# Counting one-hots with the edges innermost, and blank records stored between the node loads

## The chip, the cores and the metric

One core of a Trainium2 chip runs the whole program. The metric is the time of one execution on the device in microseconds (us), as the median of three runs. A profile is one further execution, recorded by the hardware profiler; its times count from the start of its span. The engines are called PE (TensorE matmuls), PEld (the load of a matmul's stationary operand), DVE (VectorE), ACT (ScalarE), POOL (GpSimd) and SP (SyncE, which issues DMAs).

## What is computed

A graph of 12,500 nodes with 256 features and 200,000 edges goes through two layers, each added to its input and normalised.

```python
edge_index = jnp.stack([src, dst])
x = layernorm(x + L0(x, edge_index, edge_attr_18, ...))   # attention over each node's edges, 16 heads
x = layernorm(x + L1(x, edge_index, ...))                 # differences along edges, summed at both ends
```

In layer L0 every node gets `qkv = x @ Wqkv + bqkv`; each edge takes q of its source node and k and v of its target, the softmax runs over all edges with the same source, and the weighted v are summed at that source.

## The kernel before

The kernel first sorts the edges by blocks of 128 source nodes (there are NB = 98 blocks), so that later stages can sum with matmuls. Sorted edges are records of REC = 31 words in DRAM. A block's run of records is padded, so the places that no edge fills must hold blank records. The stages run one behind the other, with a barrier between them: `project_and_count`, `place_nodes`, `sort_edges`, `attend`, `finish_attention`, `diffuse`, `finish`.

The change lies in `project_and_count` alone. This stage does three things at once:

- **It projects.** In each of 98 steps g (two to a round of the loop, with buffers h = 0 and 1), SP loads 128 rows of x, PE turns them with two transposes (L264), ACT copies the result to SBUF (L292), PE multiplies by the weights (L281, two fp32 matmuls, and L282 for the bias), and ACT copies q and k, v out of PSUM (L303, L304) and issues their stores (L306, L308).
- **It counts.** The edges are cut into 98 chunks of 128 partitions by CT = 16 edges. For chunk g, DVE compares the node number within its block with 0 to 127 (`hot_p`, L247) and the block number with 0 to 97 (`hot_b`, L249). For each of the 16 edge columns j, PE multiplies `hot_p[:, h, j]` (stationary) by `hot_b[:, h, j]` (moving) and accumulates in `count_ps` (L275). DVE may write a buffer again when the matmuls of two chunks before are done (`counted`); PE waits for both one-hots of its chunk (`hot_ready`).
- **It stores blank records.** One tile `blank` of 56 records to a partition is written to DRAM 30 times (L214), 868 KB each, by SP's queue behind all loads of x. The stage ends when these have landed (L216).

In the order of PE's program a step g is: transposes of step g + 1, the 16 counting matmuls of g, the projection of g. SP's load of step g waits until the transposes of g - 2 are done. ACT's copies of step g wait until the stores of g - 2 have landed (`rows_out`).

The two helpers give an operand a repeated dimension: `spread(ap, n)` repeats each element n times innermost, `over(ap, n)` repeats the whole row n times outermost.

Of the kernel before, what the change touches and what calls it, by code (L numbers as in the profile page):

```python
# [13 lines left out]
BF16 = mybir.dt.bfloat16  # L14
# [4 lines left out]
P = 128  # L19
# [4 lines left out]
NB = -(-N // P)  # L24
# [6 lines left out]
CT = 16  # L31
# [17 lines left out]
BLANK = 56  # L49
# [4 lines left out]
def need(engine, sem, count):  # L54

    if not (isinstance(count, int) and count <= 0):
        engine.wait_ge(sem, count)


def rounds(engine, n, body):  # L60

    body(0)
    with engine.Fori(1, n) as i:
        body(i)
# [55 lines left out]
def spread(ap, n):  # L120

    p, a = ap.shape
    return ap.unsqueeze(2).to_broadcast([p, a, n])


def over(ap, n):

    p, a = ap.shape
    return ap.unsqueeze(1).to_broadcast([p, n, a])


def project_and_count(nc, k, c, x, src, dst, Wqkv, bqkv, e, q_dram, kv_dram, rec_dram, counts):

    w = k.sb("w", [P, 2, DH * 2 + DIM])
# [10 lines left out]
    blank = k.sb("blank", [P, BLANK, REC])  # L145
    scratch = k.sb("scratch", [P, NCH * CT], I32)
    scratch2 = k.sb("scratch2", [P, NCH * CT], I32)
    at_bf = k.sb("at_bf", [P, NCH * CT], BF16)
    of_bf = k.sb("of_bf", [P, NCH * CT], BF16)
    hot_p = k.sb("hot_p", [P, 2, CT, P], BF16)  # L150
    hot_b = k.sb("hot_b", [P, 2, CT, NB], BF16)
    xT_ps = [k.ps(f"xT_ps{h}", [P, DIM]) for h in range(2)]
    qkv_ps = [k.ps(f"qkv_ps{h}", [P, DH * 2 + DIM]) for h in range(2)]
    count_ps = k.ps("count_ps", [P, NB])
# [12 lines left out]
    blanks_out = k.sem("blanks_out")  # L167
    index_step = k.sem("index_step")
    hot_ready = k.sem("hot_ready")
    counted = k.sem("counted")  # L170
    all_counted = k.sem("all_counted")
    BLANKS = ST // BLANK

    with nc.Block() as block:
        @block.gpsimd
        def _(pool):

            nc.gpsimd.memset(e["src"][:, NCH - 1, :], -1).then_inc(padded, 1)
            nc.gpsimd.memset(e["dst"][:, NCH - 1, :], 0).then_inc(padded, 1)
            nc.gpsimd.memset(blank[:, :, :], 0.0).then_inc(padded, 1)  # L180
            pool.wait_ge(padded, 3)
            nc.gpsimd.memset(blank[:, :, LOC:LOC + 1], float(2 * P - 1)).then_inc(padded, 1)
            nc.gpsimd.memset(blank[:, :, DST:DST + 1].bitcast(I32), NB * P - 1).then_inc(padded, 1)

        @block.sync
        def _(sp):
            edges = [(e["src"], src), (e["dst"], dst)]
            sp.dma_start(e["src"][:, 0:FULL, :], src[0:FULL * P * CT].rearrange("(c p j) -> p c j", p=P, j=CT)).then_inc(edges_in, 16)
            sp.wait_ge(padded, 5)
            for to, of in edges:  # L190
                sp.dma_start(to[0:LAST_P, NCH - 1, 0:LAST_T],
                             of[FULL * P * CT:E].rearrange("(p j) -> p j", j=LAST_T)).then_inc(edges_in, 16)
            sp.dma_start(w[:, :, :], Wqkv.rearrange("(a p) n -> p a n", p=P)).then_inc(weights_in, 16)
            sp.dma_start(bias[:, :], bqkv.rearrange("(a n) -> a n", a=1)).then_inc(weights_in, 16)
            sp.dma_start(e["dst"][:, 0:FULL, :], dst[0:FULL * P * CT].rearrange("(c p j) -> p c j", p=P, j=CT)).then_inc(edges_in, 16)

            sp.wait_ge(bias_step, 5)
            for n in range(3):
                sp.dma_start(bias_rows[n:n + 1, :], bias_parts[:, n]).then_inc(bias_placed, 16)

            def load(b, h, i, rows=P):

                need(sp, transposed, 2 * i + h - 1)
                sp.dma_start(xs[0:rows, h, :], x[bass.ds(b * P, rows), :]).then_inc(x_in[h], 16)
            load(0, 0, 0)
            load(1, 1, 0)
            with sp.Fori(1, NB // 2 - 1) as i:
                for h in range(2):
                    load(2 * i + h, h, i)
            load(NB - 2, 0, NB // 2 - 1)  # L210
            load(NB - 1, 1, NB // 2 - 1, NLAST)

            for n in range(BLANKS):
                sp.dma_start(rec_dram[n * P * BLANK:(n + 1) * P * BLANK, :].rearrange("(p r) w -> p r w", p=P),  # L214
                             blank[:, :, :]).then_inc(blanks_out, 16)
            sp.wait_ge(blanks_out, 16 * BLANKS)  # L216
            sp.wait_ge(edges_in, 64)

        @block.vector
        def _(dve):  # L220
            nc.vector.memset(ones_bf[:, :], 1.0).then_inc(bias_step, 1)
            dve.wait_ge(weights_in, 32)
            nc.vector.tensor_copy(bias_parts[:, 0], bias[:, :]).then_inc(bias_step, 1)
            dve.wait_ge(bias_step, 2)
            nc.vector.tensor_tensor(bias_left[:, :], bias[:, :], bias_parts[:, 0], ALU.subtract).then_inc(bias_step, 1)
            dve.wait_ge(bias_step, 3)
            nc.vector.tensor_copy(bias_parts[:, 1], bias_left[:, :]).then_inc(bias_step, 1)
            dve.wait_ge(bias_step, 4)
            nc.vector.tensor_tensor(bias_parts[:, 2], bias_left[:, :], bias_parts[:, 1], ALU.subtract).then_inc(bias_step, 1)
            dve.wait_ge(edges_in, 64)  # L230
            flat = e["src"][:, :, :].rearrange("p c j -> p (c j)")
            nc.vector.tensor_copy(e["src_f"][:, :], flat).then_inc(index_step, 1)
            nc.vector.tensor_scalar(scratch[:, :], flat, P - 1, None, ALU.bitwise_and).then_inc(index_step, 1)
            nc.vector.tensor_scalar(scratch2[:, :], flat, 7, None, ALU.arith_shift_right).then_inc(index_step, 1)
            dve.wait_ge(index_step, 3)
            nc.vector.tensor_copy(at_bf[:, :], scratch[:, :]).then_inc(index_step, 1)
            nc.vector.tensor_copy(of_bf[:, :], scratch2[:, :]).then_inc(index_step, 1)
            nc.vector.tensor_copy(e["at"][:, :], scratch[:, :])
            nc.vector.tensor_copy(e["of"][:, :], scratch2[:, :])
            dve.wait_ge(index_step, 5)  # L240

            def body(i):
                for h in range(2):
                    g = 2 * i + h

                    need(dve, counted, g - 1)
                    nc.vector.tensor_tensor(hot_p[:, h], over(c["row_bf"][:, :], CT),  # L247
                                            spread(at_bf[:, bass.ds(g * CT, CT)], P), ALU.is_equal).then_inc(hot_ready, 1)
                    nc.vector.tensor_tensor(hot_b[:, h], over(c["row_bf"][:, 0:NB], CT),  # L249
                                            spread(of_bf[:, bass.ds(g * CT, CT)], NB), ALU.is_equal).then_inc(hot_ready, 1)  # L250
            rounds(dve, NCH // 2, body)

        @block.tensor
        def _(pe):
            pe.wait_ge(weights_in, 32)
            pe.wait_ge(bias_placed, 48)
            nc.tensor.matmul(count_ps[:, :], c["zeros_bf"][:, :], c["zeros_bf"][:, 0:NB], start=True, stop=False)

            def turn(g, h, i):
                pe.wait_ge(x_in[h], 16 * i + 16)  # L260

                need(pe, xT_copied, g - 1)
                for a in range(2):
                    last = nc.tensor.transpose(xT_ps[h][:, a * P:(a + 1) * P], xs[:, h, a * P:(a + 1) * P], c["ident"][:, :])  # L264
                last.then_inc(transposed, 1)
            turn(0, 0, 0)

            def body(i, last_round):
                for h in range(2):
                    g = 2 * i + h  # L270
                    if not (last_round and h == 1):
                        turn(g + 1, 1 - h, i + h)
                    pe.wait_ge(hot_ready, 2 * g + 2)
                    for j in range(CT):
                        last = nc.tensor.matmul(count_ps[:, :], hot_p[:, h, j], hot_b[:, h, j], start=False, stop=False)  # L275
                    last.then_inc(counted, 1)
                    pe.wait_ge(xT_copied, g + 1)

                    need(pe, kv_copied, g - 1)
                    for a in range(2):  # L280
                        nc.tensor.matmul(qkv_ps[h][:, :], xT[:, h, a * P:(a + 1) * P], w[:, a], start=(a == 0), stop=False)  # L281
                    nc.tensor.matmul(qkv_ps[h][:, :], ones_bf[:, :], bias_rows[:, :], start=False, stop=True).then_inc(projected, 1)  # L282
            rounds_ahead(pe, NB // 2, body)
            nc.tensor.matmul(count_ps[:, :], c["zeros_bf"][:, :], c["zeros_bf"][:, 0:NB], start=False, stop=True).then_inc(all_counted, 1)

# [1485 lines left out]
```

## Time and profile before

| | us |
|---|---|
| median of 3 runs | 8101.79 (8097.73 to 8103.48) |
| the profiled execution's own time | 8129.19 |
| its span, from the first to the last instruction | 8127.5 |
| `project_and_count` in it | from 2.8 to about 469 |

The profile's page gives for every engine its busy time and share of the span: PE 6545.1 us (81%), PEld 4810.6 (59%), DVE 5869.3 (72%), ACT 4240.9 (52%), POOL 4980.8 (61%). These are shares over seven stages with different limits, so the stage that the change touches has to be read by itself.

### The profile page before, as it was taken

What the parts mean: (1) busy time and instruction counts of PE and PEld (TensorE: products, weight loads), DVE (VectorE), ACT (ScalarE), POOL (GpSimd) and SP (SyncE); (2) the same over time, 40 slices, a digit from 0 to 9 for tenths busy, and PEclk for the clock granted to TensorE, in tenths of its full rate; (3) what the DMA queues carried; (4) which work ended last, traced back from release to release, by engine and by line L of the source; (5) the groups of instructions that cost most, each with busy time, mean ns of one, the idle gap of its engine ahead of it and who ended that gap; (6) DMA issues with size and microseconds to landing.
All of it is one profiled execution on the core that took longest, in us unless ns stands there. A gap on an engine that the chain in (4) does not pass through costs nothing. (4 is left out here: it accounts for less than half of the span.)

```text
span 8127.5 us, 189912 instructions
## 1 busy us (share of the span) xinstructions
PE 6545.1 (81%) x41984; PEld 4810.6 (59%) x41985; DVE 5869.3 (72%) x21098; ACT 4240.9 (52%) x12397; POOL 4980.8 (61%) x4940
## 2 busy tenths in 40 slices
PE   7857777776774999999999999984788888888884
PEld 3445555555553877777777777773444444444443
DVE  9957777777775888888888888877455555555557
ACT  2223333333332666666656665651577777777773
POOL 0047777777775656566656665650477777777771
PEclk9966666666666999999999999995788888888887
DMA  3330000000001655555655555572311111111112
GB/s 96 110 137 19 19 19 19 19 19 19 19 19 49 168 162 163 159 166 164 166 157 161 163 165 162 162 150 68 11 14 14 14 14 14 14 14 14 14 14 65
DMA packets 653241, 633.15 MB, mean 78 GB/s; under 512 B 186600, under 2 KB 568143, under 8 KB 653008
## 3 DMA queue, kind: packets, MB, share of 16 engines
q0 software_dynamic: 211328, 358.86, 18.7%
q1 hardware_dynamic: 413456, 246.43, 11.2%
q10 hardware_dynamic: 28224, 25.70, 0.9%
q14 instruction: 202, 1.65, 0.1%
q8 instruction: 31, 0.51, 0.0%
HBM read 540.28 MB, written 90.16 MB: 78 GB/s over the span
## 5 line engine op out<-in xcount | busy, mean ns | idle before, releaser
L799 POOL DMA_INDIRECT attend_kv<-kv_dram,attend_rec x1680 | 1737.6, 1034 | 1192.3 <-PE attend_sum_ps L1082 687.4
L1448 POOL DMA_INDIRECT diffuse_far<-stalks_dram,diffuse_rec x1680 | 1671.6, 995 | 803.2 <-issue 510.4
L591 POOL DMA_INDIRECT records_dram<-sort_rec,sort_row x1564 | 1568.0, 1003 | 524.2 <-issue 487.2
L1561 PE MATMUL diffuse_flow_ps<-diffuse_placed,diffuse_dst_hot 128*128 128x392 f32 x3360 | 1661.7, 611 | 216.0 <-DVE diffuse_placed L1524 215.4
L1082 PE MATMUL attend_sum_ps<-attend_kv,attend_hot 128*128 128x272 f32 x3360 | 1144.2, 427 | 109.6 <-DVE attend_kv L932 94.3
L577 ACT ACTIVATE sort_table<-sort_table_ps 128x98 f32<-128x98 f32 x1568 | 396.6, 253 | 1457.5 <-PE sort_table_ps L558 1398.3
L547 PE MATMUL sort_other_ps<-all_ident,sort_src_f 128*128 128x128 f32 x1568 | 668.3, 426 | 589.5 <-DVE sort_junk_r L506 580.3
L561 PE MATMUL sort_first_ps<-sort_table,sort_hot_pT 128*128 128x98 f32 x3136 | 1045.6, 433 | 0.0
L1524 DVE SCALAR_TENSOR_TENSOR diffuse_placed<-all_row,diffuse_of,diffuse_differs 128x392 f32<-128x392 f32 x1680 | 1010.3, 623 | 0.4 <-PE diffuse_flow_ps L1561 0.3
L953 DVE TENSOR_TENSOR all_sums<-all_sums,attend_sum_ps 128x272 f32 x1680 | 727.6, 433 | 263.5 <-PE attend_sum_ps L1082 236.5
L561 PEld LDWEIGHTS sort_first_ps<-sort_table,sort_hot_pT 128*128 128x128 f32 x3136 | 792.7, 310 | 85.0 <-ACT sort_hot_pT L579 0.3
L547 PEld LDWEIGHTS sort_other_ps<-all_ident,sort_src_f 128*128 128x128 f32 x1568 | 304.6, 194 | 766.8 <-DVE sort_junk_r L506 723.0
L1561 PEld LDWEIGHTS diffuse_flow_ps<-diffuse_placed,diffuse_dst_hot 128*128 128x128 f32 x3360 | 576.8, 215 | 240.9 <-DVE diffuse_placed L1524 219.9
L1082 PEld LDWEIGHTS attend_sum_ps<-attend_kv,attend_hot 128*128 128x128 f32 x3360 | 529.8, 199 | 167.7 <-issue 106.1
L1075 PE MATMUL attend_qk_ps<-attend_q,attend_hotT 128*128 128x128 f32 x3360 | 609.2, 278 | 0.0
L820 ACT ACTIVATE attend_hot<-all_row,attend_rec 128x128 f32<-128x128 f32 x1680 | 534.1, 390 | 142.2 <-PE attend_sum_ps L1082 142.2
L506 DVE SCALAR_TENSOR_TENSOR sort_junk_r<-sort_other_ps,sort_src_f,sorting_after 128x128 bf16<-128x128 f32 x1568 | 542.4, 346 | 64.7 <-PE sort_other_ps L547 51.4
L932 DVE TENSOR_TENSOR attend_kv<-attend_kv 128x512 f32<-128x512 f32 x840 | 572.4, 682 | 0.0
L1075 PEld LDWEIGHTS attend_qk_ps<-attend_q,attend_hotT 128*128 128x128 f32 x3360 | 525.1, 196 | 71.4 <-issue 4.8
L1505 DVE TENSOR_TENSOR diffuse_differs<-diffuse_far,diffuse_near 128x32 f32<-128x32 f32 x210 | 42.5, 202 | 705.5 <-DMA diffuse_far<-stalks_dram,diffuse_rec 705.5
L1570 PEld LDWEIGHTS diffuse_near_ps<-diffuse_stalk_parts,diffuse_hotT 128*128 128x128 bf16 x1680 | 193.2, 115 | 604.1 <-issue 556.5
L1074 PE MATMUL attend_qk_ps<-attend_rpe,attend_recT 114*128 114x256 bf16 x1680 | 470.2, 280 | 97.0 <-ACT attend_hotT L828 95.5
(237 smaller groups left out, 14363.7 us busy)
## 6 DMA issues: line engine op xcount, KB each, us to landing
attend_q<-queries_dram SPq DMA_DIRECT2D x1680, 64.0 KB
attend_kv<-kv_dram,attend_rec POOLq DMA_INDIRECT x1680
diffuse_far<-stalks_dram,diffuse_rec POOLq DMA_INDIRECT x1680
records_dram<-project_blank SPq DMA_DIRECT2D x30, 868.0 KB, 22.1
attend_rec<-records_dram SPq DMA_DIRECT2D x210, 124.0 KB
diffuse_rec<-records_dram SPq DMA_DIRECT2D x210, 124.0 KB
records_dram<-sort_rec,sort_row POOLq DMA_INDIRECT x1564
kv_dram<-project_kv ACTq DMA_DIRECT2D x98, 192.0 KB, 2.2
```

The costliest lines, as they stand in the source:

```text
L506: nc.vector.scalar_tensor_tensor(junk_r[:, j], other_ps[j % 2][:, :], src_f[:, h, j:j + 1], c["after"][:, :], ALU.is_equal, ALU.mult, accu ...
L547: nc.tensor.transpose(other_ps[j % 2][:, :], src_f[:, h, j:j + 1].to_broadcast([P, P]), c["ident"][:, :]).then_inc(turned, 1)
L561: nc.tensor.matmul(first_ps[j % 2][:, :], hot_pT[:, j % 2], table[:, j % 2], start=True, stop=True).then_inc(looked_up, 1)
L591: nc.gpsimd.indirect_dma_start(rec_dram[:, :], bass.IndirectOffsetOnAxis(ap=row[0:parts, h, j:j + 1], axis=0), rec[0:parts, h, j], None).t ...
L799: nc.gpsimd.indirect_dma_start(kv[:, turn.slot, t, 0:DH + DIM], None, kv_dram[:, :], bass.IndirectOffsetOnAxis(ap=rec[:, turn.slot, t, DST ...
L932: nc.vector.tensor_tensor(values, values, pair[:, :, DH + DIM:].unsqueeze(3).to_broadcast([P, 2, H, DV]), ALU.mult).then_inc(weighted, 1)
L953: nc.vector.tensor_tensor(into, into, sum_ps[t % 2][:, 0:SUM], ALU.add).then_inc(tile_added, 1)
L1075: last = nc.tensor.matmul(qk_ps[u % 2][:, w, 0:DH], hotT[:, turn.slot, t], q[:, t], start=False, stop=True)
L1082: nc.tensor.matmul(sum_ps[t % 2][:, 0:SUM], hot[:, s.slot, t], kv[:, s.slot, t, DH:], start=True, stop=True).then_inc(tile_summed, 1)
L1448: nc.gpsimd.indirect_dma_start(far[:, turn.slot, t], None, stalks_dram[:, :], bass.IndirectOffsetOnAxis(ap=rec[:, turn.slot, t, DST:DST + ...
L1524: nc.vector.scalar_tensor_tensor(placed[:, t], spread(c["row"][:, 0:NB], STALK), of[:, turn.slot, t:t + 1], over(differs[:, turn.slot, t], ...
L1561: nc.tensor.matmul(flow_ps[:, :, :], dst_hot[:, turn.slot, t], placed[:, t], start=False, stop=False).then_inc(tile_into, 1)
```

## The change

The one-hots get the edge dimension innermost: `hot_p` is [128, 2, 128, 16] instead of [128, 2, 16, 128], and `hot_b` likewise. Their first operand is a new tile `row_rep` with each node number repeated 16 times, filled once by DVE; their second is a row of 16 edges repeated over the outer dimension. The matmul's operands `hot_p[:, h, :, j]` and `hot_b[:, h, :, j]` then take every 16th element of bf16 (a step of 32 bytes) instead of neighbours. The 30 stores of blank records move from behind the loads of x to rounds 1 to 30 of the loop that issues them, one behind each pair of loads.

```diff
-    hot_p = k.sb("hot_p", [P, 2, CT, P], BF16)
-    hot_b = k.sb("hot_b", [P, 2, CT, NB], BF16)
+    row_rep = k.sb("row_rep", [P, P, CT], BF16)
+    hot_p = k.sb("hot_p", [P, 2, P, CT], BF16)
+    hot_b = k.sb("hot_b", [P, 2, NB, CT], BF16)
...
-            with sp.Fori(1, NB // 2 - 1) as i:
+            with sp.Fori(1, BLANKS + 1) as i:
+                for h in range(2):
+                    load(2 * i + h, h, i)
+                sp.dma_start(rec_dram[bass.ds((i - 1) * P * BLANK, P * BLANK), :].rearrange("(p r) w -> p r w", p=P),
+                             blank[:, :, :]).then_inc(blanks_out, 16)
+            with sp.Fori(BLANKS + 1, NB // 2 - 1) as i:
                 for h in range(2):
                     load(2 * i + h, h, i)
             load(NB - 2, 0, NB // 2 - 1)
             load(NB - 1, 1, NB // 2 - 1, NLAST)
-
-            for n in range(BLANKS):
-                sp.dma_start(rec_dram[n * P * BLANK:(n + 1) * P * BLANK, :].rearrange("(p r) w -> p r w", p=P),
-                             blank[:, :, :]).then_inc(blanks_out, 16)
...
             nc.vector.memset(ones_bf[:, :], 1.0).then_inc(bias_step, 1)
+            nc.vector.tensor_copy(row_rep[:, :, :], spread(c["row_bf"][:, :], CT)).then_inc(index_step, 1)
...
-                    nc.vector.tensor_tensor(hot_p[:, h], over(c["row_bf"][:, :], CT),
-                                            spread(at_bf[:, bass.ds(g * CT, CT)], P), ALU.is_equal).then_inc(hot_ready, 1)
-                    nc.vector.tensor_tensor(hot_b[:, h], over(c["row_bf"][:, 0:NB], CT),
-                                            spread(of_bf[:, bass.ds(g * CT, CT)], NB), ALU.is_equal).then_inc(hot_ready, 1)
+                    nc.vector.tensor_tensor(hot_p[:, h], row_rep[:, :, :],
+                                            over(at_bf[:, bass.ds(g * CT, CT)], P), ALU.is_equal).then_inc(hot_ready, 1)
+                    nc.vector.tensor_tensor(hot_b[:, h], row_rep[:, 0:NB, :],
+                                            over(of_bf[:, bass.ds(g * CT, CT)], NB), ALU.is_equal).then_inc(hot_ready, 1)
...
-                        last = nc.tensor.matmul(count_ps[:, :], hot_p[:, h, j], hot_b[:, h, j], start=False, stop=False)
+                        last = nc.tensor.matmul(count_ps[:, :], hot_p[:, h, :, j], hot_b[:, h, :, j], start=False, stop=False)
```

The waits on `index_step` count one more. Nothing else differs.

## Rows read from the trace of the kernel before

**Rows 1.** Busy us of each engine (instructions), granted clock, DMA share, GB/s, by stretch.
```profile
44.00:394.00 350.00, 302.10 (x2068) 149.77 (x2067) 350.00 (x180) 93.66 (x270) 0.00 (x0) 1.00 0.32 101
...
414.00:469.40 55.40, 0.09 (x1) 0.00 (x0) 0.00 (x0) 0.91 (x3) 0.00 (x0) 0.54 0.98 401
```

**Rows 2.** Costliest groups of 28 to 410 us: shapes, busy us, mean ns, idle before.
```profile
L247 DVE TENSOR_TENSOR project_hot_p<-sorting_row_bf,project_at_bf 128x2048 bf16<-128x2048 bf16 x98 | 224.0, 2285 | 0.0
...
L249 DVE TENSOR_TENSOR project_hot_b<-sorting_row_bf,project_of_bf 128x1568 bf16<-128x1568 bf16 x98 | 175.1, 1787 | 0.0
L275 PE MATMUL project_count_ps<-project_hot_b,project_hot_p 128*128 128x98 bf16 x1552 | 87.5, 208 | 57.4 <-DVE project_hot_b L249 57.4
```

**Rows 3.** Instructions in order of time near 200 us: start, duration, [idle before <-releaser].
```profile
200.12 0.89 PE L275 MATMUL project_count_ps<-project_hot_b,project_hot_p 128*128 128x98 bf16 x16 [0.54 <-DVE project_hot_b L249]
...
204.02 0.90 PE L275 MATMUL project_count_ps<-project_hot_b,project_hot_p 128*128 128x98 bf16 x16 [0.54 <-DVE project_hot_b L249]
```

**Rows 4.** Instructions in order of time, the loop's first chunks (28 to 41 us).
```profile
28.20 2.29 DVE L247 TENSOR_TENSOR project_hot_p<-sorting_row_bf,project_at_bf 128x2048 bf16<-128x2048 bf16 x1
...
32.24 1.49 PE L275 MATMUL project_count_ps<-project_hot_b,project_hot_p 128*128 128x98 bf16 x16 [7.33 <-DVE project_hot_b L249]
...
37.51 0.89 PE L275 MATMUL project_count_ps<-project_hot_b,project_hot_p 128*128 128x98 bf16 x16
...
38.24 1.95 PE L281 MATMUL project_qkv_ps<-project_w,project_xT 128*128 128x512 f32 x4
...
40.70 0.88 PE L275 MATMUL project_count_ps<-project_hot_b,project_hot_p 128*128 128x98 bf16 x16
```

**Rows 5.** Instructions in order of time, the end of the stage.
```profile
399.12 48.48 SPq L214 DMA_DIRECT2D records_dram<-project_blank  x30
...
413.87 0.22 PE L284 MATMUL project_count_ps<-sorting_zeros_bf 128*128 128x98 bf16 x1
...
469.45 0.14 POOL L340 IOTA place_number_i<- 128x14 int32 x1 [464.64 <-ACTq L337]
```

**Rows 6.** DMA issues of 399 to 470 us: count, KB each, median us to landing.
```profile
records_dram<-project_blank SPq DMA_DIRECT2D x30, 868.0 KB, 22.1
kv_dram<-project_kv ACTq DMA_DIRECT2D x5, 192.0 KB, 9.4
```

**Rows 7.** DMA issues over the whole span, the same columns.
```profile
kv_dram<-project_kv ACTq DMA_DIRECT2D x98, 192.0 KB, 2.2
```

**Rows 8.** DVE's groups over the whole span: shapes, busy us, mean ns, idle before.
```profile
L970 DVE TENSOR_TENSOR attend_found_row<-attend_node_ps,attend_absent 128x128 f32<-128x128 f32 x210 | 80.7, 384 | 0.0
...
L987 DVE TENSOR_TENSOR attend_shifted<-attend_compat,attend_node_ps 128x128 f32<-128x128 f32 x210 | 58.3, 277 | 4.2 <-PE attend_node_ps L1117 4.2
...
L983 DVE TENSOR_TENSOR attend_fall<-attend_found_row,attend_maxima_row 128x16 f32<-128x16 f32 x210 | 38.2, 182 | 0.0
...
L944 DVE TENSOR_TENSOR all_sums<-all_sums,attend_keep 128x16 f32 x210 | 35.6, 170 | 0.0
...
L232 DVE CAST sorting_src_f<-sorting_src 128x1568 f32<-128x1568 int32 x1 | 1.0, 977 | 4.8 <-DMA sorting_dst<-in_dst_dram 4.8
...
L223 DVE CAST project_bias_parts<-project_bias 1x512 bf16<-1x512 f32 x1 | 0.4, 415 | 11.7 <-DMA project_bias<-in_L_gnn_bqkv_dram 11.7
```

**Rows 9.** ACT's groups over the whole span, the same columns.
```profile
L837 ACT ACTIVATE attend_found_row<-attend_maxima_row 128x16 f32<-128x16 f32 x210 | 45.4, 216 | 0.0
L860 ACT ACTIVATE attend_keep<-attend_fall 128x16 f32<-128x16 f32 x210 | 45.4, 216 | 199.6 <-DVE attend_fall L983 195.6 <-issue 4.1
```

**Rows 10.** PE's groups over the whole span, the same columns.
```profile
L1117 PE MATMUL attend_node_ps<-attend_maxima_row,attend_hotT 128*128 128x16 f32 x3360 | 415.6, 265 | 11.3 <-DVE attend_maxima_row L979 11.3
L1111 PE MATMUL attend_node_ps<-attend_lastsT,attend_hot 128*128 128x17 f32 x3360 | 405.2, 263 | 0.0
```

**Rows 11.** PEld's groups over the whole span, the same columns.
```profile
L1074 PEld LDWEIGHTS attend_qk_ps<-attend_rpe,attend_recT 114*128 114x128 bf16 x1680 | 166.8, 99 | 185.8 <-issue 168.4
...
L1099 PEld LDWEIGHTS attend_recT_ps<-attend_ident_bf,attend_rec 128*114 128x114 bf16 x1680 | 137.6, 142 | 103.3 <-issue 75.7
```

More of the change, by code:

```diff
@@ L234, in _ @@
             nc.vector.tensor_scalar(scratch2[:, :], flat, 7, None, ALU.arith_shift_right).then_inc(index_step, 1)
-            dve.wait_ge(index_step, 3)
+            dve.wait_ge(index_step, 4)
             nc.vector.tensor_copy(at_bf[:, :], scratch[:, :]).then_inc(index_step, 1)
@@ L239, in _ @@
             nc.vector.tensor_copy(e["of"][:, :], scratch2[:, :])
-            dve.wait_ge(index_step, 5)
+            dve.wait_ge(index_step, 6)
             def body(i):
```

## The prediction

> **What bounds the kernel now.** The whole-span shares mix seven stages, so I read the stretches of the one stage that changes [rows 1]. From 44 to 394 us DVE is busy for all of 350 us, PE for 302, ACT for 94; the DMA share is 0.32. From 414 to 469 us nothing computes, and the DMA share is 0.98. So the stage has two limits: DVE in the loop, then the DMA engines.
>
> Next come the groups of the loop [rows 2]. DVE does only the two one-hots, 2285 and 1787 ns. That is about one element per ns: the records overlap by 0.17 us, and a chunk takes 3.90 us, as two counting bursts that start at 200.12 and 204.02 show [rows 3]. Each burst has waited 0.54 us for DVE.
>
> What PE would need without DVE stands at the start of the loop, where PE is behind and finds its one-hots ready [rows 4]: bursts start at 37.51 and 40.70, so a chunk takes 3.19 us. Of this, 0.73 us passes from the first counting matmul to the projection at 38.24, which is 46 ns for each of 16 matmuls, and the other 2.46 us are projection and transposes. The granted clock is 1.00 there, PE's upper level of 2.4 GHz [rows 1]; 98 columns then take 41 ns, so 5 ns of the 46 are fixed.
>
> Last, the end of the stage [rows 5]. SP issues the blanks from 399.12 on; PE's last matmul of the loop is at 413.87; the next stage's first work is at 469.45. The 30 stores are 868 KB each [rows 6], 26.7 MB, and 401 GB/s is what flows in that stretch.
>
> **The change part by part.**
>
> *Blank stores.* They leave the end. What remains behind PE's last matmul is ACT's last copies and stores; a kv store lands in 2.2 us when nothing else is queued [rows 7], and about as much again goes to the copies and issues, so I estimate 4.3 us. The gap from 414.1 to 469.45 us was 55.3, so 51 us come off. In the loop the stores hide under a DMA share of 0.32: a blank takes 868 KB at 401 GB/s, 2.2 us for two chunks. On SP's queue the loads of the next round stand behind a blank. SP spends 48.48 us on 30 issues, 1.6 us each, and a load has two chunks of time before PE needs it; 1.6 + 2.2 us fits in two chunks at any rate below. ACT's kv stores share the engines. With many blanks queued they landed in 9.4 us [rows 6], but in the loop one blank at most is ahead. So I cost the stores in the loop at nothing; the cover is gone if a kv landing exceeds two chunks less ACT's own work on one (an estimate: 1.5 us).
>
> *The one-hots on DVE.* All operands get unit steps innermost. No row shows a two-input bf16 instruction of that kind. Above, it stays at 2285 and 1787 ns; below, it goes at the rate of a one-input cast, which does 1568 elements in 977 ns, 0.52 ns each [rows 8], giving 1.2 and 1.0 us. I take the fast value. It makes the first burst start at about 30.4 instead of 32.24 us [rows 4], and DVE then needs 2.0 us a chunk, less than PE in every case.
>
> *The fill of `row_rep`.* 2048 elements, 2.3 us at most by the rate above, lie in the 11.7 us in which DVE waits for the bias [rows 8]: nothing.
>
> *The matmuls.* Here lies the outcome. Both operands are now read with a step of 32 bytes. No row shows such a read by PE with a length that could bind. The only one, 16 fp32 columns with a step of 36 bytes, has records of 265 ns beside 263 for the same with neighbours [rows 10], but a weight load takes 99 ns and more [rows 11], longer than 16 columns, so a surcharge could hide there. Other engines tell more. DVE writes 128 elements with a step of 36 bytes in 384 ns and with unit step in 277 [rows 8], 0.84 ns more for each; it reads 16 with that step in 182 ns and without in 170, 0.75 more. Its unit rate is 1.04, so a far step costs DVE 1.79 (read) to 1.88 ns an element. ACT, however, needs 216 ns for 16 elements both ways [rows 9], which shows no cost over its 0.84 ns an element. So the bounds for a column of the moving operand are PE's own 0.42 ns and DVE's 1.88, with ACT's 0.84 between.
>
> I take 1.79, the read cost on DVE: it is the only row that measures a far-step read and shows a surcharge beyond noise, and if the time belongs to the memory and not to the engine, PE, which wants elements faster than either, feels it most. Then 98 columns take 175 ns and a matmul 180; 16 make 2.88 us; a chunk takes 2.46 + 2.88 = 5.34 us, PE binds, and the DVE gain is lost behind it.
>
> The Trainium skill (Advanced Engine Details and Errata, Memory Cachelines) says that SBUF is read in lines of 16 bytes, that full speed needs at least two hits on a line, and that another line at each access costs a penalty. DVE's surcharge agrees with it, ACT's 16 elements don't show it; by that rule the cases without a surcharge would fall away.
>
> *The weight load.* The stationary operand has 128 columns with the same step. A load hides under the matmul before it if it is shorter. Below, it stays short (128 columns of bf16 have records of 99 ns, paced at 46); above, 128 columns at 1.79 ns are 229 ns, longer than the matmul. That 114 columns take 142 ns [rows 11], more than 128, shows that there is a fast kind of load. I take the load as hidden and keep 229 ns as the upper end.
>
> The Trainium skill (TensorE: Matmul & The Clock Gate, Part 2) says that the fast weight load is on for 128 weights of a type other than fp32, with steps between columns up to 1,024 elements. By that rule a step of 16 would keep it; rows 11 agree as far as the number of weights goes.
>
> *Sum.* The first burst starts at 30.4; the first chunk takes about 2 us more than the others, as now (5.27 against 3.19 [rows 4]); 98 chunks of 5.34 make 523 us; the tail is 4.3. The next stage starts at 560.0 instead of 469.45: 90.6 us later. All other stages are as they are. The profiled execution took 8129.19 us, 27 above the median; on the median of 8101.8 the sum gives **8192 us**.
>
> **The rivals**, each with the same sum (30.4 + 2 + 98 chunks + 4.3):
>
> - *Faster: PE reads far steps as ACT does, 0.84 ns a column, or anything below about 1.2.* A matmul takes 86 ns, 16 make 1.38, a chunk 3.84: 413 us, 56 earlier, **8046**. For it: ACT's two equal rows. Against it: DVE's. The same time, 8050, comes out if reads cost nothing but DVE does not speed up, so that this part of the change doesn't do what it is written for: the loop stays at 3.90 us and the 51 us of the blanks remain. The sign turns where a chunk takes about 4.4 us, that is at 122 ns a matmul.
> - *Faster still: no surcharge and DVE fast.* A chunk takes 3.2 us: 350 us, 119 earlier, **7983**. For it: the two equal PE rows. Against it: their shortness.
> - *Slower still: the weight load loses its speed too.* It takes 229 + 5 ns, 16 make 3.74, a chunk 6.20: 644 us, 175 later, **8277**.
> - *Blanks in the way.* If kv stores landed in 9.4 us in 30 rounds, then at 3.2 us a chunk ACT would hold a round for about 4.5 us, 135 us in all, which takes back the gain of the fastest case; at 5.34 us two chunks are 10.7 us and nothing is lost. Against it: only one blank is queued at a time.
>
> **How the numbers follow.** Four-fold reads with a hidden load (8192) 0.36; loads exposed (8277) 0.17; two-fold reads, or DVE unchanged (8046 to 8050) 0.25; no surcharge (7983) 0.16; the rest, blanks in the way above all, 0.06. A difference of 0.2%, 16 us, is about what a measurement of this kernel can tell from no change. Faster sums to 0.16 + 0.25 and 0.01 of the rest, 0.42; slower to 0.36 + 0.17, 0.53; 0.05 is left for the same. The likeliest case alone spans 8165 to 8210, from 1.6 to 1.9 ns a column. The cases have both signs, so the range must reach over them: 7985, where the fastest case begins, to 8280, which leaves out about half of that case and what lies above the slowest.
>
> **What would show it.** In the profile after: the counting matmuls no longer wait for DVE, and from the first of a burst to the projection pass about 2.9 us instead of 0.73; DVE's one-hots take 1.2 and 1.0 us; DVE is idle for over half of the loop; blanks land in a few us; the next stage starts 4 us behind PE's last matmul. The prediction is wrong if that burst stays under 1.95 us (then the kernel is faster), if it passes 3.5 us (then the weight load counts), or if ACT waits for stores in the rounds with blanks.

## The result: slower by 2.7%, and the profile after

The changed kernel takes 8318.37 us in the median of four runs (8315.91 to 8322.71), the kernel before 8100.19 in the median of its four. The ratio is 1.027 with a 95% interval of 1.0252 to 1.0287. The forecast was slower, by 90 us; it is 218, and 8318 lies above the range of 7985 to 8280.

First the stretches of the stage, as in [rows 1]: busy us of PE, PEld, DVE, ACT and POOL, then granted clock, DMA share, GB/s.

```profile
44.00:394.00 350.00, 350.00 (x1179) 192.15 (x1178) 107.63 (x102) 53.44 (x153) 0.00 (x0) 0.75 0.34 124
394.00:694.00 300.00, 300.00 (x1011) 165.36 (x1010) 90.74 (x86) 45.77 (x131) 0.00 (x0) 0.75 0.20 65
```

PE is now busy without a gap and DVE for under a third of the time. The column that matters is the granted clock: 0.75 instead of 1.00. The groups of the loop, here from 28 to 600 us, answer to [rows 2]:

```profile
L284 PE MATMUL project_qkv_ps<-project_w,project_xT 128*128 128x512 f32 x334 | 279.8, 992 | 0.0
L278 PE MATMUL project_count_ps<-project_hot_b,project_hot_p 128*128 128x98 bf16 x1344 | 261.2, 364 | 5.4 <-DVE project_hot_b L252 5.4
...
L250 DVE TENSOR_TENSOR project_hot_p<-project_row_rep,project_at_bf 128x2048 bf16<-128x2048 bf16 x86 | 105.4, 1225 | 392.1 <-PE project_count_ps L278 392.1
...
L252 DVE TENSOR_TENSOR project_hot_b<-project_row_rep,project_of_bf 128x1568 bf16<-128x1568 bf16 x85 | 82.3, 968 | 0.0
```

DVE's part did what it was written for: 1225 and 968 ns instead of 2285 and 1787. It now waits for PE, 392 of these 572 us. The order of time shows one chunk, to be read beside [rows 3, 4]:

```profile
199.97 3.10 PE L278 MATMUL project_count_ps<-project_hot_b,project_hot_p 128*128 128x98 bf16 x16
...
202.90 3.38 PE L284 MATMUL project_qkv_ps<-project_w,project_xT 128*128 128x512 f32 x4
...
206.21 0.39 PE L285 MATMUL project_qkv_ps<-project_bias_rows,project_ones_bf 3*128 3x512 bf16 x1
...
206.53 0.44 PE L267 MATMUL project_xT_ps<-all_ident,project_x 128*128 128x128 f32 x2
...
206.80 3.11 PE L278 MATMUL project_count_ps<-project_hot_b,project_hot_p 128*128 128x98 bf16 x16
```

A chunk takes 6.83 us. The burst, from 199.97 to the projection at 202.90, takes 2.93. The projection, whose instructions the change doesn't touch, takes 3.38 us where it took 1.95 [rows 4], close to double, which fits PE's lower level of 1.2 GHz for most of that time. The bias matmul (0.39) and the transposes (0.44) behind it take what they took before. The three stretches of this chunk, with the columns of [rows 1], show it in the granted clock:

```profile
199.97:202.90 2.93, 2.93 (x19) 2.38 (x17) 0.00 (x0) 0.97 (x3) 0.00 (x0) 0.93 0.41 134
202.90:206.21 3.31, 3.31 (x5) 1.02 (x5) 2.11 (x2) 0.00 (x0) 0.00 (x0) 0.55 0.00 0
206.21:206.80 0.59, 0.59 (x4) 0.36 (x4) 0.00 (x0) 0.17 (x1) 0.00 (x0) 1.00 0.00 0
```

The clock is 0.93 in the burst, 0.55 in the projection and 1.00 behind it. So in this chunk it falls at the end of the burst, is low while the projection runs, and is back at its end.

The start of the loop shows how it came to that, in order of time:

```profile
36.52 3.10 PE L278 MATMUL project_count_ps<-project_hot_b,project_hot_p 128*128 128x98 bf16 x16
...
39.44 1.90 PE L284 MATMUL project_qkv_ps<-project_w,project_xT 128*128 128x512 f32 x4
...
41.86 3.11 PE L278 MATMUL project_count_ps<-project_hot_b,project_hot_p 128*128 128x98 bf16 x16
...
44.80 2.98 PE L284 MATMUL project_qkv_ps<-project_w,project_xT 128*128 128x512 f32 x4
```

The projection at 39.44 still runs in 1.90 us, and this chunk takes 5.34 us (36.52 to 41.86), the forecast figure. From 44.80 on the projection is slow. The burst is as long before the fall as later (2.92 us here, 2.93 at 200 us), but the clock is up in nearly all of either, so this doesn't tell what a low clock would do to it; the interleaved kernel below does. (The first chunk isn't shown: its projection, at 32.99, took 3.00 us, as that of the kernel before took 3.46 at 33.53. PE had been idle ahead of both.)

The end of the stage in order of time, beside [rows 5]:

```profile
697.93 0.22 PE L287 MATMUL project_count_ps<-sorting_zeros_bf 128*128 128x98 bf16 x1
...
701.14 0.14 POOL L343 IOTA place_number_i<- 128x14 int32 x1 [695.37 <-POOLq L175]
```

The DMA issues of 20 to 700 us (count, KB each, median us to landing), beside [rows 6]:

```profile
records_dram<-project_blank SPq DMA_DIRECT2D x30, 868.0 KB, 4.3
kv_dram<-project_kv ACTq DMA_DIRECT2D x98, 192.0 KB, 2.3
```

The blanks land in 4.3 us each, kv stores in 2.3 against 2.2 [rows 7], and the next stage begins 3.0 us behind PE's last matmul instead of 55. It begins at 701.1 instead of 469.45, 231.7 us later. The two spans differ by only 187 us: the profiled execution of before, 29 us above its median, took 45 us longer behind this stage, 41 of them in `attend`, which the change doesn't touch. The medians differ by 218, some 14 us less than the stage. What follows the stage took 7613 to 7658 us in the profiles of all the kernels here, so 14 us say nothing of the change.

### The profile page after: what moved, and what is told of

Its sections match the earlier page's. It is cut to its first block and busy times, and to the rows that moved or that the text cites. A ratio compares the mean times of both kernels' runs of the same rounds, so it can differ in the third digit from the quotient of the medians.

```text
span 8314.2 us, 189974 instructions
## 1 busy us (share of the span) xinstructions
PE 6849.8 (82%) x41984; PEld 4988.3 (60%) x41985; DVE 5688.4 (68%) x21099; ACT 4241.3 (51%) x12397; POOL 4979.1 (60%) x4940
## 5 line engine op out<-in xcount | busy, mean ns | idle before, releaser
L509 DVE SCALAR_TENSOR_TENSOR sort_junk_r<-sort_other_ps,sort_src_f,sorting_after 128x128 bf16<-128x128 f32 x1568 | 539.3, 344 | 65.2 <-PE sort_other_ps L550 52.6
L1463 ACT ACTIVATE diffuse_hot<-all_row,diffuse_rec 128x128 bf16<-128x128 f32 x1680 | 510.7, 389 | 39.0 <-DMA diffuse_rec<-records_dram 39.0
```

Of the source, the lines that this page charges most:

```text
L509: nc.vector.scalar_tensor_tensor(junk_r[:, j], other_ps[j % 2][:, :], src_f[:, h, j:j + 1], c["after"][:, :], ALU.is_equal, ALU.mult, accu ...
```

## The experiments

Two questions: which of PE's two reads makes the burst slow, and by what rule of the step; and whether the slow burst itself brings the clock down. My theory was the moving operand, at a time per 16-byte piece of memory, and the burst as the cause of the fall. Below, a read with the step of 32 bytes is called far, one of neighbours near. Each kernel below, but for the first and the last, keeps everything else of the changed kernel.

**The blank stores alone** (the kernel before, with the stores moved into the loop).

```diff
-            with sp.Fori(1, NB // 2 - 1) as i:
+            with sp.Fori(1, BLANKS + 1) as i:
                 for h in range(2):
                     load(2 * i + h, h, i)
+                sp.dma_start(rec_dram[...], blank[:, :, :]).then_inc(blanks_out, 16)
+            with sp.Fori(BLANKS + 1, NB // 2 - 1) as i:
...
```

> The kernel before with only the blank stores moved into the loop of the loads. If the stores cost nothing in the loop: a chunk stays at 3.90 us (bound by VectorE), the next stage starts about 4 us behind PE's last matmul, at 418 us instead of 469, and the time is 51 us below before, about 8050. Rival, the stores get in the way of the loads or the kv stores: the chunk of the first 60 steps grows beyond 3.95 us, ScalarE waits for DMAs in the loop, and less than 40 us are won.

Measured: 8048.48 us beside 8104.14 for the kernel before, ratio 0.9931 (0.9914 to 0.9947); the chunk stays at 3.90 us and the next stage starts at 416.8, 52.6 us earlier. The 51 us are there, and the stores cost nothing in the loop.

**Only the moving operand far.**

```diff
-    hot_p = k.sb("hot_p", [P, 2, P, CT], BF16)
+    hot_p = k.sb("hot_p", [P, 2, CT, P], BF16)
...
-    nc.tensor.matmul(count_ps[:, :], hot_p[:, h, :, j], hot_b[:, h, :, j], ...)
+    nc.tensor.matmul(count_ps[:, :], hot_p[:, h, j], hot_b[:, h, :, j], ...)
```

> The changed kernel, with only the moving operand (hot_b) read with the step of 32 bytes; hot_p has its old layout and its old instruction of 2.29 us, which PE's 5 to 7 us a chunk hide. If the moving read sets the 183 ns of a matmul: the burst of 16 takes 2.9 us again, the granted clock falls to about 0.75, a chunk takes 6.8 us. Rival, the weight load sets it (128 columns at 1.43 ns): the burst falls to 0.73 to 0.9 us, the clock stays 1.0, and VectorE binds at about 3.2 us a chunk, 3.25 at most. Third, both reads share one path: the burst lies between, at 1.5 to 2.2 us.

Measured: 8328.51 us in one run. The stretch from 44 to 300 us, with the columns of [rows 1]:

```profile
44.00:300.00 256.00, 256.00 (x862) 122.47 (x862) 118.53 (x76) 39.24 (x113) 0.00 (x0) 0.75 0.34 123
```

One chunk of it in order of time:

```profile
203.21 3.02 PE L278 MATMUL project_count_ps<-project_hot_b,project_hot_p 128*128 128x98 bf16 x16
...
206.05 2.78 PE L284 MATMUL project_qkv_ps<-project_w,project_xT 128*128 128x512 f32 x3
```

The burst is 2.84 us, the clock 0.75: the moving read alone gives nearly all of it. (One record of the projection is missing here.)

**Only the stationary operand far.**

```diff
-    hot_b = k.sb("hot_b", [P, 2, NB, CT], BF16)
+    hot_b = k.sb("hot_b", [P, 2, CT, NB], BF16)
...
-    nc.tensor.matmul(count_ps[:, :], hot_p[:, h, :, j], hot_b[:, h, :, j], ...)
+    nc.tensor.matmul(count_ps[:, :], hot_p[:, h, :, j], hot_b[:, h, j], ...)
```

> The changed kernel, with only the stationary operand (hot_p) read with the step of 32 bytes; hot_b has its old layout and its old instruction of 1.79 us. If the moving read sets the matmul's time: the burst falls to 0.73 us if the weight load keeps its pace of 46 ns, to 1.7 us if it falls to the pace of the fp32 loads (107 ns), so a chunk takes 3.2 to 4.2 us with the clock at 1.0. Rival, the weight load sets it: 2.9 us a burst, clock 0.75, 6.8 us a chunk.

Measured: 8000.93 us in one run, the next stage at 374.1. A burst in order of time:

```profile
202.12 1.16 PE L278 MATMUL project_count_ps<-project_hot_b,project_hot_p 128*128 128x98 bf16 x16
...
203.12 1.95 PE L284 MATMUL project_qkv_ps<-project_w,project_xT 128*128 128x512 f32 x4
```

The burst is 1.00 us, 62.5 ns a matmul: the far weight load is slower than 46 ns but faster than the slow load of the expectation (1.7 us a burst), and far below the moving read's 178. The projection is back at 1.95 us.

**Two, four and eight edges innermost** (S = 2, 4, 8; steps of 4, 8 and 16 bytes). `hot_p` changes as `hot_b` does, and `row_rep` repeats each number S times.

```diff
-    hot_b = k.sb("hot_b", [P, 2, NB, CT], BF16)
+    hot_b = k.sb("hot_b", [P, 2, CT // S, NB, S], BF16)
...
-    nc.tensor.matmul(count_ps[:, :], hot_p[:, h, :, j], hot_b[:, h, :, j], ...)
+    nc.tensor.matmul(count_ps[:, :], hot_p[:, h, j // S, :, j % S], hot_b[:, h, j // S, :, j % S], ...)
```

> The changed kernel with 2 edges innermost instead of 16: hot_p and hot_b are [8][column][2], so PE reads with a step of 4 bytes and VectorE still has unit steps, in pairs. If the time per column is a time per 16-byte piece of memory (1.87 ns) shared by the columns in it, 4 columns share one, 0.47 ns: the matmul takes 46 to 52 ns, the burst 0.75 to 0.85 us, the clock stays 1.0, and if VectorE keeps 1.2 and 1.0 us, a chunk takes 3.2 to 3.3 us, the next stage starts at about 355 us and the time is about 7985. Rival 1, any step beyond neighbours costs PE the full 1.87 ns: as the changed kernel, 8318. Rival 2, VectorE falls back to one element per ns with pairs: 3.9 us a chunk, 8050.

> The changed kernel with 4 edges innermost: PE reads with a step of 8 bytes, two columns to a 16-byte piece of memory. If a piece costs 1.87 ns and its columns share it, a column costs 0.93 ns: a matmul takes 92 to 97 ns, the burst 1.5 us; with the clock at 1.0 a chunk takes 4.0 us, the next stage starts at about 425 us. Rival, a threshold (nothing below a step of 16 bytes, the full cost from there): the burst is 0.74 us as with 2 edges, the chunk 3.2 us, the next stage starts at 351 us.

> The changed kernel with 8 edges innermost: a step of 16 bytes, one column to a 16-byte piece. Both theories of the read (a shared piece, or a threshold at 16 bytes) expect what the step of 32 bytes gave: a burst of 2.9 us, clock about 0.75, a chunk of 6.8 us, the next stage at 701 us. If the pieces are of 32 bytes, two columns still share one: a burst of 1.5 us, a chunk of 4.0 us.

Measured, with 2 edges: 7967.26 us, ratio 0.9827 (0.9811 to 0.9844), the fastest of all kernels here. Its chunk in order of time, with DVE's two instructions:

```profile
200.27 0.90 PE L278 MATMUL project_count_ps<-project_hot_b,project_hot_p 128*128 128x98 bf16 x16
...
201.01 1.94 PE L284 MATMUL project_qkv_ps<-project_w,project_xT 128*128 128x512 f32 x4
...
201.33 1.23 DVE L250 TENSOR_TENSOR project_hot_p<-project_row_rep,project_at_bf 128x2048 bf16<-128x2048 bf16 x1 [1.09 <-PE project_count_ps L278]
...
202.47 0.97 DVE L252 TENSOR_TENSOR project_hot_b<-project_row_rep,project_of_bf 128x1568 bf16<-128x1568 bf16 x1
...
203.48 0.90 PE L278 MATMUL project_count_ps<-project_hot_b,project_hot_p 128*128 128x98 bf16 x16
```

A burst of 0.74 us, a chunk of 3.21, and DVE as fast as with 16 edges: unit steps in pairs are enough for it. With 4 edges, one run of 8037.93 us; a burst in order of time:

```profile
202.18 1.62 PE L278 MATMUL project_count_ps<-project_hot_b,project_hot_p 128*128 128x98 bf16 x16
203.63 1.92 PE L284 MATMUL project_qkv_ps<-project_w,project_xT 128*128 128x512 f32 x4
```

With 8 edges, one run of 8318.46 us, clock 0.75; a burst in order of time:

```profile
200.41 3.06 PE L278 MATMUL project_count_ps<-project_hot_b,project_hot_p 128*128 128x98 bf16 x16
203.29 3.43 PE L284 MATMUL project_qkv_ps<-project_w,project_xT 128*128 128x512 f32 x4
```

Bursts of 0.74, 1.45 and 2.88 us for steps of 4, 8 and 16 bytes, and for 32 bytes 2.84 with the moving operand alone, 2.93 with both. With 5 ns a matmul taken off, a column costs 0.42, 0.87, 1.79 and, from the 2.84, 1.76 ns. Halving the columns in a 16-byte piece doubles the time, and beyond one column it doesn't grow. The threshold theory, which wanted 0.74 us with 4 edges, falls; so does a piece of 32 bytes.

**The same instructions in another order on PE.** The two projection matmuls go between the counting matmuls, and their waits (for the copies of xT and kv) go ahead of these.

```diff
                     for j in range(CT):
                         last = nc.tensor.matmul(count_ps[:, :], hot_p[:, h, :, j], hot_b[:, h, :, j], start=False, stop=False)
+                        if j % 8 == 5:
+                            a = j // 8
+                            nc.tensor.matmul(qkv_ps[h][:, :], xT[:, h, a * P:(a + 1) * P], w[:, a], start=(a == 0), stop=False)
                     last.then_inc(counted, 1)
-                    ...
-                    for a in range(2):
-                        nc.tensor.matmul(qkv_ps[h][:, :], xT[:, h, a * P:(a + 1) * P], w[:, a], start=(a == 0), stop=False)
```

> The changed kernel with another order of the same instructions on PE: the two fp32 projection matmuls of a chunk stand behind the 6th and the 14th counting matmul instead of behind all 16, so that slow and dense work alternate in shorter stretches. If the clock falls because the slow reads come in one stretch of 2.9 us, it stays at 1.0 or falls less, the projection takes its 1.95 us and a chunk 5.4 us, the next stage starts at 560 us. Rival, the share of slow reads in PE's time sets it, whatever their order: clock about 0.75, 6.8 us, 701 us.

Measured: 8177.16 us in one run, beside 8318 for the order of the changed kernel. The stretch from 44 to 300 us, with the columns of [rows 1]:

```profile
44.00:300.00 256.00, 256.00 (x1102) 160.33 (x1102) 101.35 (x96) 50.24 (x144) 0.00 (x0) 1.00 0.43 157
```

One chunk of it in order of time:

```profile
200.54 1.27 PE L281 MATMUL project_count_ps<-project_hot_b,project_hot_p 128*128 128x98 bf16 x6
201.63 1.04 PE L284 MATMUL project_qkv_ps<-project_w,project_xT 128*128 128x512 f32 x2
202.51 1.62 PE L281 MATMUL project_count_ps<-project_hot_b,project_hot_p 128*128 128x98 bf16 x8
203.95 1.04 PE L284 MATMUL project_qkv_ps<-project_w,project_xT 128*128 128x512 f32 x2
204.82 0.52 PE L281 MATMUL project_count_ps<-project_hot_b,project_hot_p 128*128 128x98 bf16 x2
...
205.87 1.26 PE L281 MATMUL project_count_ps<-project_hot_b,project_hot_p 128*128 128x98 bf16 x6
```

The clock is 1.00, the two halves of the projection take 1.04 us each, the chunk 5.33 us, and the next stage starts at 560.4. There are as many far reads as in the changed kernel, and they fill a larger share of PE's time, yet the clock stays up. It even rises among them. The start of the loop in order of time:

```profile
37.10 0.69 PE L267 MATMUL project_xT_ps<-all_ident,project_x 128*128 128x128 f32 x2
37.58 1.29 PE L281 MATMUL project_count_ps<-project_hot_b,project_hot_p 128*128 128x98 bf16 x6
38.69 1.92 PE L284 MATMUL project_qkv_ps<-project_w,project_xT 128*128 128x512 f32 x2
...
46.21 1.92 PE L284 MATMUL project_qkv_ps<-project_w,project_xT 128*128 128x512 f32 x2
47.92 1.65 PE L281 MATMUL project_count_ps<-project_hot_b,project_hot_p 128*128 128x98 bf16 x8
49.39 1.04 PE L284 MATMUL project_qkv_ps<-project_w,project_xT 128*128 128x512 f32 x2
```

The transposes take 0.69 us and a half of the projection 1.92, up to 46.21; from 49.39 on a half takes 1.04. In the changed kernel, transposes of 0.69 us (at 48.24) lie in a stretch (47.70 to 48.70) whose granted clock is 0.50, so PE starts this loop at its lower level and leaves it by 49.39. (The column of the granted clock reads 1.00 from the start here; the durations tell the level.) Six far matmuls take 1.11 us at the lower level (37.58 to 38.69) and 1.09 at the upper (200.54 to 201.63): the time of a far read hardly hangs on PE's clock.

So the 141 us between the two kernels (701.1 to 560.4) are the clock's, and they hang on how the slow reads lie in time, not on their number or share.

**Half of the matmuls far**, the first 8 of a chunk: the kernel with 2 edges innermost, with `hot_b` split into `far_b` (16 edges innermost, 8 of them filled) and `near_b`.

```diff
-    nc.tensor.matmul(count_ps[:, :], hot_p[...], hot_b[:, h, j // 2, :, j % 2], ...)
+    nc.tensor.matmul(count_ps[:, :], hot_p[...], far_b[:, h, :, j] if j < CT // 2 else near_b[:, h, j - CT // 2], ...)
```

> The kernel with 2 edges innermost, but the moving operand of the first 8 counting matmuls of a chunk is read with the step of 32 bytes, that of the other 8 with neighbours. The burst should take 8 x 178 + 8 x 46 ns = 1.8 us. If the clock falls with any far-step matmuls in a chunk: clock about 0.75, 1.8 + 3.9 = 5.7 us a chunk, the next stage at about 595 us. Rival, it falls only when they fill PE's time for longer: clock 1.0, 1.8 + 2.46 = 4.25 us a chunk, the next stage at about 453 us.

Measured: 8113.02 us in one run, beside one of 8089.24 of the kernel before. The next stage starts at 452.9. A chunk in order of time:

```profile
202.73 1.60 PE L283 MATMUL project_count_ps<-project_far_b,project_hot_p 128*128 128x98 bf16 x8
204.15 0.55 PE L283 MATMUL project_count_ps<-project_near_b,project_hot_p 128*128 128x98 bf16 x8
204.54 1.95 PE L289 MATMUL project_qkv_ps<-project_w,project_xT 128*128 128x512 f32 x4
```

Eight far matmuls in 1.42 us, eight near in 0.39, the projection at 1.95: the clock holds at 1.00 from 44 to 300 us, as the rival in the expectation said. The stage ends 17 us before that of [rows 5] and yet the one run is 24 us above the one beside it; single runs of the kernel before spread from 8089 to 8118, so only the stage's own times are used here.

In the table, times are medians of several runs for the kernel before, the blanks alone, 2 edges and the changed kernel, and one run for the others.

| kernel | burst us | clock | chunk us | next stage at | time us |
|---|---|---|---|---|---|
| before | 0.73 | 1.00 | 3.90 | 469 | 8100 |
| blanks alone | 0.73 | 1.00 | 3.90 | 417 | 8048 |
| 2 edges innermost | 0.74 | 1.00 | 3.21 | 351 | 7967 |
| stationary far | 1.00 | 1.00 | 3.46 | 374 | 8001 |
| 4 edges | 1.45 | 1.00 | 3.89 | 415 | 8038 |
| half far | 1.81 | 1.00 | 4.27 | 453 | 8113 |
| changed, interleaved | 2.99, in three parts | 1.00 | 5.33 | 560 | 8177 |
| moving far | 2.84 | 0.75 | 6.83 | 704 | 8329 |
| 8 edges | 2.88 | 0.75 | 6.83 | 702 | 8318 |
| changed (16 edges) | 2.93 | 0.75 | 6.83 | 701 | 8318 |

## Why the prediction was wrong

**The step that failed: the other 2.46 us of a chunk.** The prediction took projection and transposes at the 2.46 us of [rows 4] and the clock at 1.00 as given, and asked of the slow reads only how long they last. They measured 3.90 us (6.83 less 2.93). 98 times 1.44 us is 141 us, and the sum's 560.0 plus 141 is the measured 701. That it fits to the microsecond is luck: 98 bursts of 2.93 instead of 2.88 us add 5 us, and the earlier first burst, the first chunks (one still took 5.34 us) and the shorter tail take 5 off. The clock had been read from a stretch in which PE did dense work or waited half a microsecond; that a burst in which PE is never idle, but reads slowly, would bring it down was not among the rivals. Nor did a sign of being wrong watch for it: the burst lay between 1.95 and 3.5 us and ACT waited for no store, as the prediction asked, and the time was still off. The interleaved order shows that it was the clock: with it at 1.00 a chunk takes 5.33 us, against 5.34 in the sum, and the next stage starts at 560.4, against 560.0, though its first chunks ran at the lower level.

**The matmuls: right.** The burst was put at 2.88 us and measured 2.93. The price of 1.79 ns a column came from 16 elements that DVE read with a far step [rows 8]; PE's column costs 1.76 to 1.79. That the two agree so closely is partly luck: the figure rests on 12 ns of 16 elements, and no run shows that both engines pay for the same thing. PE's own rows [rows 10] didn't show the cost, as the prediction had warned; ACT's equal rows [rows 9] said nothing of PE. The rule of the Trainium skill (Advanced Engine Details and Errata, Memory Cachelines) on lines of 16 bytes held in kind: the time goes by lines. It asks for at least two hits on a line; here two columns of a line still cost 0.87 ns each, twice PE's 0.42, and only four ran at that.

**The weight load: right that it hides.** Alone it paces a matmul at 62.5 ns, not at the 229 kept as the upper end, so the slowest rival's mechanism (8277) fell although its time came nearest. The rule of the Trainium skill (TensorE: Matmul & The Clock Gate, Part 2) that steps between columns keep the fast load agrees in so far as 62.5 ns is far below those 229, though a load of neighbours keeps up with 46.

**DVE: right**, 1225 and 968 ns for the forecast 1.2 and 1.0 us, and the first burst at 30.01 us for 30.4. **The fill: right that it hides.** It took 2.53 us, more than the 2.3 put at most, but inside DVE's wait for the bias, which still leaves 8.95 us idle.

**The blank stores: right in the total.** 51 us was forecast, 52.6 is what the stores alone bring in the profile (469.45 to 416.8). Two terms were mis-sized: an issue costs SP 0.36 us in the loop, not 1.6, and the tail is 3.0 us, not 4.3. The 1.6 came from 30 issues back to back; that SP waited there for room in a full queue is likely, but no run shows it.

## What to carry to other kernels

Before a layout is turned to suit one engine, price it at every reader: a matmul's moving operand of bf16 ran here at full speed with four columns in each 16 bytes, at half with two, and an inner dimension of 2 gave DVE all of its gain and cost PE nothing. When a stretch of PE's work becomes slow without being idle, read the granted clock of what stands behind it too, and try the same instructions in alternating order before giving up the slow read. Work that can hide, as the blank stores did, belongs under whatever loop has DMA time to spare.

## What was not expected of the hardware

PE's granted clock averaged 0.75 over 350 us in which the profile shows PE busy all the time; the bursts of far reads before each fall lasted 2.84 to 2.93 us. In the three kernels whose slow reads lay in stretches of at most 1.5 us between other matmuls (4 edges, half far, interleaved) it was 1.00, and in the interleaved one it rose while they went on. The first two keep the projection in one piece, so that alone doesn't bring the clock down; the interleaved one keeps all far reads, so their number and share alone don't either. Stretches between 1.5 and 2.84 us, and what else the clock follows, were not tried.
